# Cross attention's value products for blocks of four heads, in a post-norm decoder layer on eight cores

## The chip, the cores and the metric

One Trainium2 chip. The kernel runs on its 8 cores, one batch element on each, and no core talks to another. The metric is device time in microseconds (us) of the slowest core, the median of several executions.

## The reference

`x` and `ctx_4096` are 8 x 128 x 512, one 128 x 512 slice per core, in f32. Three sub-layers, each followed by `layernorm(x + ...)`: self attention (32 heads of 16, 8 key heads, rotary, causal), cross attention, and a linear layer with two of eight low-rank experts per row. The change touches cross attention alone:

```python
hidden = concatenate([context, latents], axis=1)            # 128 + 128 = 256 keys
q = (latents @ Wq).reshape(b, 128, 4, 8, 128)               # 32 heads of 128, in 4 groups
k = (hidden @ Wk).reshape(b, 256, 4, 128)
v = (hidden @ Wv).reshape(b, 256, 4, 128)
attn = softmax(einsum('bqhgd,bkhd->bhgqk', q, k) / sqrt(128))
out = einsum('bhgqk,bkhd->bqhgd', attn, v).reshape(b, 128, 4096)
return out @ Wo                                             # 4096 x 512
```

## The kernel before

Every engine has its own instruction list, written out by hand; order between engines is by semaphores that count up. Products that need f32 accuracy are split: an operand is rounded to the `fp32r` type ("high") and the remainder is kept beside it ("low"), and three products stand in for one (high x high, high x low, low x high).

**Weights.** A stream of 1 MB blocks n = 0, 1, ... comes in by DMA to `raw` (4 slots). Block 0 is cross attention's key weights, 1 the value weights; the query weights of head block b are n = 2, 3, 4, 6, 8, 10, 12, 14 (`q_block`) and the output weights n = 5, 7, 9, 11, 13, 15, 16, 17 (`o_block`). Each block is four pieces of 128 x 512. ScalarE rounds a piece into `wh` (`weights_high`, recorded at L778, the line of the helper `copy`), GpSimd subtracts into `wl` (L362). `wh` and `wl` have 6 slots, so ScalarE, ahead of the first piece of block n, waits until block n - 6 has been used for the last time: `act.wait_ge(*LAST_USE(n - SPLITS))` (L793). For an output block that is `xout_done, 2 * b + 2`, which counts units whose output product is done. So n = 17 waits for the last use of n = 11, the output weights of head block 3: for `xout_done` = 8, units 0 to 7.

**Cross attention.** 32 heads are 8 blocks b of four heads (`HB`), and 16 units u of two heads; unit u belongs to block u // 2. A loop over u = 0 to 15 is called "step u" below. In a step TensorE runs, in this order:

1. in even steps the transposes of the next block's queries (`transpose_queries`),
2. the scores of unit u + 1 (`cross_scores`, six products of 256 columns),
3. the transposes of unit u's probabilities (`cross_transpose`, four; waits for `xp_normed`),
4. half of the query projection of block u // 2 + 2, while there is one (six products of 512 columns),
5. `cross_outs(OUT_HALVES[u])`: so many heads of the output product, in order (three products of 512 columns for each head, into bank `XY`),
6. `cross_values(u)`: six products of 256 columns into bank `XO`. It waits for `xpt_hi` of unit u (ScalarE's rounding of the transposed probabilities, `cross_pt_high`), and for `xo_split` of the unit before, since `XO` is one bank.

The loop starts with step 0 without scores. The last steps differ a little: step 15 runs two heads of output ahead, the sum with x1 (`add_x1`) and the last three heads after its value products.

VectorE in step u: `split_out(u - 1)` (rounds `XO` into `xoh`, subtracts into `xol`), `cross_max(u + 1)`, in even steps `queries_low`, `cross_pt_low(u)`, `cross_norm(u + 1)`. ScalarE in step u: in even steps `queries_high`, then `cross_pt_high(u)`, `cross_exp(u + 1)`, in odd steps `queries_copy`, then **four pieces of weights** (`weights_high(2)` twice). ScalarE has rounded 22 pieces before step 0, and step u brings block n = 7 + u, so step 10 brings n = 17, the last.

```python
OUT_SLOTS = 4
OUT_HALVES = [0] + [2] * 6 + [1] * 5 + [3] * 3 + [1]
```

Summed up, `OUT_HALVES` has put out 15 heads by the end of step 9 and 16 heads (units 0 to 7) by the end of step 10.

Of the kernel before, what the change touches and what calls it, by code (L numbers as in the profile page):

```python
# [17 lines left out]
F32 = mybir.dt.float32  # L18
F32R = mybir.dt.float32r
# [7 lines left out]
P = 128  # L27
B, T, D = 8, 128, 512
C = D // P
# [11 lines left out]
HB = 4  # L41
QBLOCKS = XH // HB
BLOCK_G = XH // XG // HB
# [5 lines left out]
ER = E * R  # L49
# [3 lines left out]
BIAS_ROWS = 3  # L53
# [13 lines left out]
def o_block(b):  # L67
    return 5 + 2 * b if b < QBLOCKS - 2 else 2 + QBLOCKS + b
# [5 lines left out]
AG = ER + E  # L74
RAWS, SPLITS = 4, 6
EARLY = 4
OUT_SLOTS = 4
OUT_HALVES = [0] + [2] * 6 + [1] * 5 + [3] * 3 + [1]
X1_STEP = NU - 4


def decoder(nc, x, xt_in, context, sa_wq, sa_wkv, sa_wo, stream, lora, base_b, table, out):
    with ExitStack() as ctx:
        def sbuf(name, shape, dt=F32, scope=ctx):
            return scope.enter_context(nc.sbuf_tensor(name, shape, dt))

        def sem(name):
            return ctx.enter_context(nc.semaphore(name))
# [23 lines left out]
        cx_raw = sbuf("cx_raw", [P, C, T])  # L112
# [3 lines left out]
        kraw = sbuf("kraw", [P, D])  # L116
        kh = sbuf("kh", [P, XG, KEYS], F32R)
        kl = sbuf("kl", [P, XG, KEYS], F32R)
        vh = sbuf("vh", [P, 2, XG, XD], F32R)
        vl = sbuf("vl", [P, 2, XG, XD], F32R)  # L120
# [24 lines left out]
        xa = ExitStack()  # L145
        wh += [sbuf(f"wh{i}", [P, C, D], F32R, xa) for i in range(EARLY, SPLITS)]
        wl += [sbuf(f"wl{i}", [P, C, D], F32R, xa) for i in range(EARLY, SPLITS)]
        qraw = sbuf("qraw", [P, D], F32, xa)
        xqh = sbuf("xqh", [P, 2, HB, T], F32R, xa)
        xql = sbuf("xql", [P, 2, HB, T], F32R, xa)  # L150
        xp = sbuf("xp", [P, 2, 2, KEYS], F32, xa)
        xpth = sbuf("xpth", [P, 2, 2, 2 * T], F32R, xa)
        xptl = sbuf("xptl", [P, 2, 2, 2 * T], F32R, xa)
        xoh = sbuf("xoh", [P, OUT_SLOTS, 2 * T], F32R, xa)
        xol = sbuf("xol", [P, OUT_SLOTS, 2 * T], F32R, xa)
        xmax = sbuf("xmax", [P, 2, 2], F32, xa)
        xsum = sbuf("xsum", [P, 2, 2, 2], F32, xa)
        bias = sbuf("bias", [BIAS_ROWS, D], F32, xa)
        bias_hi = sbuf("bias_hi", [BIAS_ROWS, D], F32R, xa)
        bias_lo = sbuf("bias_lo", [BIAS_ROWS, D], F32, xa)  # L160
        bias_rows = sbuf("bias_rows", [BIAS_ROWS, D], F32R, xa)
        kept = sbuf("kept", [BIAS_ROWS, 1], F32, xa)
        spread = sbuf("spread", [P, 3], F32, xa)
        std_cols = sbuf("std_cols", [P, BIAS_ROWS], F32R, xa)
        std_rows = sbuf("std_rows", [BIAS_ROWS, T], F32R, xa)
        lw = sbuf("lw", [P, T], F32, xa)
        x2t = sbuf("x2t", [P, C, T], F32, xa)
        wlow = sbuf("wlow", [P, ER], F32, xa)
        top = sbuf("top", [P, 8], F32, xa)
        topi = sbuf("topi", [P, 8], U32, xa)  # L170
        topf = sbuf("topf", [P, TOPK], F32, xa)
# [28 lines left out]
        xpt_ready, xpt_hi, xpt_split = sem("xpt_ready"), sem("xpt_hi"), sem("xpt_split")  # L200
        xo_ready, xo_hi, xo_split, xout_done = (sem(n) for n in ("xo_ready", "xo_hi", "xo_split", "xout_done"))
# [15 lines left out]
        XS, XPT, XO, XQT, XQ, XY = bank[0:2], bank[2:4], bank[4], bank[5], bank[6], bank[7]  # L217
# [30 lines left out]
        def raw_count(n):  # L248

            return 16 * (n // RAWS + 1)  # L250

        HALVES = [slice(a * (D // 2), (a + 1) * (D // 2)) for a in range(2)]

# [21 lines left out]
        def piece_no(n, j):  # L275
            return n * C + j + 1
# [52 lines left out]
        def _(pool):  # L329
# [37 lines left out]
            pool.tensor_tensor(flat(cxl[:]), x1[:], flat(cxh[:]).bitcast(F32), ALU.subtract).then_inc(x1p_split, 1)  # L367

            pool.wait_ge(raw_in[BASE % RAWS], raw_count(BASE))
            for c in range(C):  # L370
                skip = base_rows(c)[:, c * P:(c + 1) * P]
# [17 lines left out]
        def _(pe):  # L389
# [9 lines left out]
            def run(o, ops, first=True, last=True):  # L399
                for i, (l, r) in enumerate(ops):  # L400
                    mm = pe.matmul(o, l, r, start=(first and i == 0), stop=(last and i == len(ops) - 1),  # L401
                                   skip_group_check=True)
                return mm
# [171 lines left out]
            def project_queries(b, halves=(0, 1)):  # L575
                n = q_block(b)
                for half in halves:
                    pe.wait_ge(w_split, piece_no(n, 2 * half + 1))
                    if half == 0:
                        if b == 0:  # L580
                            pe.wait_ge(x1_split, 2)
                            pe.wait_ge(at_copied, C)
                        else:
                            pe.wait_ge(xq_copied, b)
                    mm = run(XQ[:], times_block(xth, xtl, n, range(2 * half, 2 * half + 2)), half == 0, half == 1)
                    if half == 1:
                        mm.then_inc(xq_done, 1)
# [28 lines left out]
                    .then_inc(xpt_ready, 1)  # L616

            def cross_values(u):
                g = u // 2 // BLOCK_G
                pe.wait_ge(xpt_hi, u + 1)  # L620
                if u >= 1:
                    pe.wait_ge(xo_split, u)
                ops = []
                for s in range(2):
                    ops += [(vl[:, s, g, :], xpth[:, u % 2, s, :]), (vh[:, s, g, :], xpth[:, u % 2, s, :])]
                run(XO[:, 0:2 * T], ops, True, False)
                pe.wait_ge(xpt_split, u + 1)
                run(XO[:, 0:2 * T], [(vh[:, s, g, :], xptl[:, u % 2, s, :]) for s in range(2)], False, True)\
                    .then_inc(xo_ready, 1)

            def cross_out(u, heads=(0, 1)):

                n, slot = o_block(u // 2), u % OUT_SLOTS
                pe.wait_ge(xo_hi, u + 1)
                if u % 2 == 0:
                    pe.wait_ge(w_split, piece_no(n, C - 1))
                high, low = [], []
                for j in heads:
                    cols, h = slice(j * T, (j + 1) * T), 2 * (u % 2) + j
                    high += [(xoh[:, slot, cols], wl[n % SPLITS][:, h, :]), (xoh[:, slot, cols], wh[n % SPLITS][:, h, :])]  # L640
                    low += [(xol[:, slot, cols], wh[n % SPLITS][:, h, :])]
                run(XY[:], high, (u, heads[0]) == (0, 0), False)
                pe.wait_ge(xo_split, u + 1)
                mm = run(XY[:], low, False, (u, heads[-1]) == (NU - 1, 1))
                if heads[-1] == 1:
                    mm.then_inc(xout_done, 1)
# [9 lines left out]
            def cross_outs(count):  # L656

                while count:
                    u, j = divmod(next(next_half), 2)
                    if j == 0 and count >= 2:  # L660
                        next(next_half)
                        cross_out(u)
                        count -= 2
                    else:
                        cross_out(u, (j,))
                        count -= 1
# [52 lines left out]
            for u in range(NU):  # L719
                b = u // 2 + 2  # L720
# [10 lines left out]
                if b < QBLOCKS:  # L731
                    project_queries(b, (u % 2,))
                cross_outs(OUT_HALVES[u])
                cross_values(u)
# [5 lines left out]

            pe.wait_ge(xpt_split, NU)
            pe.wait_ge(raw_in[LORA % RAWS], raw_count(LORA))
            pe.wait_ge(base_skip, C)
            warm_up(WARM_NORM, IDLE)
# [29 lines left out]
        def _(act):  # L774
            pieces = iter(ACT_PIECES)

            def copy(o, i, scale=1.0):
                return act.activation(o, i, ACT.Copy, scale=scale)  # L778
# [90 lines left out]

            def cross_pt_high(u):  # L870
                act.wait_ge(xpt_ready, u + 1)
                if u >= 2:
                    act.wait_ge(xo_ready, u - 1)
                copy(xpth[:, u % 2], XPT[u % 2][:, :].rearrange("p (s n) -> p s n", s=2)).then_inc(xpt_hi, 1)

            brought = iter(range(6))

# [57 lines left out]
            for u in range(NU):  # L935
                b = u // 2 + 2
# [38 lines left out]
        def _(dve):  # L975
# [8 lines left out]
            def low(o, whole, high):  # L984
                return dve.tensor_tensor(o, whole, high.bitcast(F32), ALU.subtract)  # L985
# [146 lines left out]

            def cross_pt_low(u):
                dve.wait_ge(xpt_hi, u + 1)
                low(xptl[:, u % 2], XPT[u % 2][:, :].rearrange("p (s n) -> p s n", s=2), xpth[:, u % 2]).then_inc(xpt_split, 1)

            def split_out(u):
                dve.wait_ge(xo_ready, u + 1)
                if u >= OUT_SLOTS:
                    dve.wait_ge(xout_done, u - OUT_SLOTS + 1)  # L1140
                dve.tensor_copy(xoh[:, u % OUT_SLOTS], XO[:, 0:2 * T]).then_inc(xo_hi, 1)  # L1141
                dve.wait_ge(xo_hi, u + 1)
                low(xol[:, u % OUT_SLOTS], XO[:, 0:2 * T], xoh[:, u % OUT_SLOTS]).then_inc(xo_split, 1)

# [35 lines left out]
            cross_norm(0)  # L1182
            cross_max(1)
            cross_pt_low(0)
            queries_low(1)
            cross_norm(1)
            for u in range(1, NU):
                split_out(u - 1)
                if u + 1 < NU:
                    cross_max(u + 1)  # L1190
                if u % 2 == 0 and u // 2 + 1 < QBLOCKS:
                    queries_low(u // 2 + 1)
                cross_pt_low(u)
                if u + 1 < NU:
                    cross_norm(u + 1)
# [85 lines left out]
```

## Time and profile before

| | |
|---|---|
| median of 3 runs | 137.56 us (137.48 to 137.56) |
| the profiled execution | 137.4 us, of it the span of its slowest core (core 4) 135.6 us |
| spans of the 8 cores | 134.5 to 135.6 us |
| mean granted TensorE clock of the cores | 0.987 to 0.998 |
| busy share of the span | PE 95%, GpSimd 78%, ScalarE 70%, VectorE 64% |

PE is TensorE's products, PEld its weight loads (they run beside the products), DVE VectorE, ACT ScalarE, POOL GpSimd. A product's row has its start and a duration that runs on into the next product's; how long a product occupies TensorE is read from start to start. An engine's row ends with the idle time ahead of it and what ended that. In the chain that ended last, each piece is followed back to what released it. Step 2 of cross attention starts at 58.40 us, step 10 at 95.05.

### The profile page before, as it was taken

What the parts mean: (1) busy time and instruction counts of PE and PEld (TensorE: products, weight loads), DVE (VectorE), ACT (ScalarE), POOL (GpSimd) and SP (SyncE); (2) the same over time, 40 slices, a digit from 0 to 9 for tenths busy, and PEclk for the clock granted to TensorE, in tenths of its full rate; (3) what the DMA queues carried; (4) which work ended last, traced back from release to release, by engine and by line L of the source; (5) the groups of instructions that cost most, each with busy time, mean ns of one, the idle gap of its engine ahead of it and who ended that gap; (6) DMA issues with size and microseconds to landing.
All of it is one profiled execution on the core that took longest, in us unless ns stands there. A gap on an engine that the chain in (4) does not pass through costs nothing.

```text
span 135.6 us, 2507 instructions; the slowest of 8 cores (134.5 to 135.6 us)
## 1 busy us (share of the span) xinstructions
PE 128.3 (95%) x846; PEld 104.8 (77%) x846; DVE 86.3 (64%) x209; ACT 95.1 (70%) x231; POOL 106.4 (78%) x109
## 2 busy tenths in 40 slices
PE   7989999999999999999999999999999999999940
PEld 1776776657888889899899889988999888875820
DVE  0044978567322468877777586798878978537752
ACT  3002997877898899998886986999985544605261
POOL 7000599989999999999999999999999999940000
PEclk9999999999999999999999999999999999999996
DMA  3879999999764764674774674584585000000002
GB/s 88 243 173 180 266 355 274 329 336 256 297 186 159 288 196 167 256 215 140 268 234 157 227 254 147 225 263 138 217 302 175 1 0 0 0 5 0 0 0 77
DMA packets 5682, 24.06 MB, mean 177 GB/s; under 512 B 675, under 2 KB 1955, under 8 KB 3366
## 3 DMA queue, kind: packets, MB, share of 16 engines
q1 hardware_dynamic: 5382, 23.75, 54.5%
q10 hardware_dynamic: 288, 0.15, 0.4%
q8 instruction: 7, 0.11, 0.3%
q14 instruction: 5, 0.04, 0.1%
HBM read 23.64 MB, written 0.26 MB: 176 GB/s over the span
## 4 chain that ended last, share of the span: by engine, by line
PE 91%; DVE 5%; issue 1%; ACT 1%; DVEq 0%
PE bank L401 58%; PE bank L392 13%; PE bank L501 3%; PE bank L423 3%; PE bank L759 3%; PE bank L479 2%; PE bank L528 2%; PE bank L416 2%; PE bank L468 2%; PE bank L447 1%; DVE stats L1054 1%; PE bank L752 1%; DVE share_of L1045 1%; PE bank L440 1%; PE bank L765 1%
## 5 line engine op out<-in xcount | busy, mean ns | idle before, releaser
L362 POOL TENSOR_TENSOR wl<-raw,wh 128x512 fp32r<-128x512 f32 x72 | 90.3, 1320 | 1.0 <-ACT wh L778 0.6
L778 ACT ACTIVATE wh<-raw 128x512 fp32r<-128x512 f32 x66 | 36.7, 632 | 1.4 <-DMA raw<-in_stream 0.8
L778 ACT ACTIVATE xpth<-bank 128x512 fp32r<-128x512 f32 x16 | 9.6, 601 | 11.4 <-PE bank L392 11.4
L401 PE MATMUL bank<-wh,xtl 128*128 128x512 f32 x40 | 17.0, 426 | 0.0
L401 PE MATMUL bank<-wl,xth 128*128 128x512 f32 x40 | 15.7, 393 | 0.0
L401 PE MATMUL bank<-wh,xth 128*128 128x512 f32 x40 | 15.7, 393 | 0.0
L1129 DVE TENSOR_SCALAR xp<-bank,xsum 128x256 f32<-128x256 f32 x32 | 14.0, 480 | 0.6
L866 ACT ACTIVATE bank<-bank,xmax 128x256 f32<-128x256 f32 x32 | 14.3, 450 | 0.0
L1120 DVE TENSOR_REDUCE xmax<-bank 128x2 f32<-128x512 f32 x16 | 11.0, 686 | 3.7 <-PE bank L401 3.7
L985 DVE TENSOR_TENSOR xptl<-bank,xpth 128x512 fp32r<-128x512 f32 x16 | 11.0, 687 | 3.2 <-ACT xpth L778 3.1
L401 PE MATMUL bank<-wl,xoh 128*128 128x512 f32 x32 | 12.9, 402 | 0.0
L401 PE MATMUL bank<-wh,xoh 128*128 128x512 f32 x32 | 12.5, 390 | 0.0
L1141 DVE CAST xoh<-bank 128x256 fp32r<-128x256 f32 x16 | 6.8, 423 | 7.3 <-PE bank L401 7.2
L401 PE MATMUL bank<-wh,xol 128*128 128x512 f32 x32 | 10.7, 390 | 0.0
L392 PE MATMUL bank<-ident,xp 128*128 128x128 f32 x64 | 9.7, 274 | 0.0
L401 PE MATMUL bank<-kh,xql 128*128 128x256 f32 x32 | 9.5, 297 | 0.0
L401 PE MATMUL bank<-kh,xqh 128*128 128x256 f32 x32 | 9.1, 284 | 0.0
L351 POOL CAST cxh<-cx_raw 128x512 fp32r<-128x512 f32 x1 | 0.6, 616 | 10.8 <-DMA cx_raw<-in_context 10.8
L401 PE MATMUL bank<-kl,xqh 128*128 128x256 f32 x32 | 9.0, 283 | 0.0
L812 ACT ACTIVATE probs<-bank,smax 128x128 f32<-128x128 f32 x32 | 8.9, 377 | 0.1
L401 PEld LDWEIGHTS bank<-wh,xth 128*128 128x128 f32 x40 | 7.5, 188 | 1.8
L881 ACT ACT_TABLE_LOAD x6 | 7.7, 1283 | 1.3 <-PEq L1274 1.2
(159 smaller groups left out, 287.9 us busy)
## 6 DMA issues: line engine op xcount, KB each, us to landing
raw<-in_stream SPq DMA_DIRECT2D x17, 1024.0 KB, 6.2
raw<-in_stream SPq DMA_DIRECT2D x4, 512.0 KB, 11.5
wq<-in_wq SPq DMA_DIRECT2D x4, 256.0 KB, 4.0
wo<-in_wo SPq DMA_DIRECT2D x1, 1024.0 KB, 11.5
raw<-in_lora SPq DMA_DIRECT2D x1, 528.0 KB, 3.9
wkv<-in_wkv SPq DMA_DIRECT2D x2, 256.0 KB, 5.7
xt<-in_xt SPq DMA_DIRECT2D x1, 256.0 KB, 3.7
cx_raw<-in_context SPq DMA_DIRECT2D x1, 256.0 KB, 6.1
```

Of the source, the lines that this page charges most:

```text
L362: pool.tensor_tensor(piece(wl, n, j), piece(raw, n, j), piece(wh, n, j).bitcast(F32), ALU.subtract).then_inc(w_split, 1)
L392: last = pe.transpose(dst[:, j * P:(j + 1) * P], s, ident[:])
L401: mm = pe.matmul(o, l, r, start=(first and i == 0), stop=(last and i == len(ops) - 1), skip_group_check=True)
L423: mm = pe.matmul(QB[a][:, 0:D // 2], xt[:, c, :], wq[:, a, c, :], start=(c == 0), stop=(c == C - 1), skip_group_check=True)
L778: return act.activation(o, i, ACT.Copy, scale=scale)
L812: last = act.activation(probs[:, g % 2, i, :], SC[g % len(SC)][:, i * T:(i + 1) * T], ACT.Exp, bias=smax[:, g % len(SC), i:i + 1])
L866: last = act.activation(s, s, ACT.Exp, bias=xmax[:, u % 2, j:j + 1], accum_out=xsum[:, u % 2, 0, j:j + 1])
L881: act.activation(unread[:, i:i + 1], eps[:], function)
L985: return dve.tensor_tensor(o, whole, high.bitcast(F32), ALU.subtract)
L1120: dve.tensor_reduce(xmax[:, u % 2, :], XS[u % 2][:, :].rearrange("p (j k) -> p j k", j=2), AX_X, ALU.max, negate=True).then_inc(xmax_set, 1)
L1129: last = dve.tensor_scalar(xp[:, u % 2, j, :], XS[u % 2][:, j * KEYS:(j + 1) * KEYS], xsum[:, u % 2, 1, j:j + 1], None, ALU.mult)
L1141: dve.tensor_copy(xoh[:, u % OUT_SLOTS], XO[:, 0:2 * T]).then_inc(xo_hi, 1)
```

## The change

Value products are made once for a block of four heads, in the odd step, with 512 columns; the last block (b = 7, `WHOLE`) still in two steps of 256 columns. `xpth`, `xptl`, `xoh` and `xol` are laid out by block, `XO` is split by one copy and one subtraction of 512 columns, and the semaphores of `XO` count value steps (9 of them) in place of units. The list `OUT_HALVES` is changed so that a block's output is not asked for before its value products. To make room in memory, `bias_lo`, `x2t`, `lw` and `wlow` now lie over buffers that are dead by then. `xout_done` still counts units, and ScalarE's program around `weights_high` is unchanged.

```diff
-OUT_SLOTS = 4
-OUT_HALVES = [0] + [2] * 6 + [1] * 5 + [3] * 3 + [1]
+OUT_SLOTS = 2
+OUT_HALVES = [0] * 2 + [2] * 6 + [1] * 4 + [3] * 2 + [4, 1]
+WHOLE = QBLOCKS - 1
...
-        xpth = sbuf("xpth", [P, 2, 2, 2 * T], F32R, xa)
-        xptl = sbuf("xptl", [P, 2, 2, 2 * T], F32R, xa)
-        xoh = sbuf("xoh", [P, OUT_SLOTS, 2 * T], F32R, xa)
-        xol = sbuf("xol", [P, OUT_SLOTS, 2 * T], F32R, xa)
+        xpth = sbuf("xpth", [P, 2, 2, HB * T], F32R, xa)
+        xptl = sbuf("xptl", [P, 2, 2, HB * T], F32R, xa)
+        xoh = sbuf("xoh", [P, OUT_SLOTS, HB * T], F32R, xa)
+        xol = sbuf("xol", [P, OUT_SLOTS, HB * T], F32R, xa)
...
+        def unit(u):
+            return slice((u % 2) * 2 * T, (u % 2 + 1) * 2 * T)
+        def value_steps(u):
+            return u // 2 + 1 if u // 2 < WHOLE else WHOLE + u - 2 * WHOLE + 1
...
             def cross_values(u):
-                g = u // 2 // BLOCK_G
+                b, g = u // 2, u // 2 // BLOCK_G
+                if b < WHOLE and u % 2 == 0:
+                    return
+                cols = slice(0, HB * T) if b < WHOLE else unit(u)
+                o = XO[:, 0:cols.stop - cols.start]
                 pe.wait_ge(xpt_hi, u + 1)
-                if u >= 1:
-                    pe.wait_ge(xo_split, u)
+                if b >= 1:
+                    pe.wait_ge(xo_split, value_steps(u) - 1)
                 ops = []
                 for s in range(2):
-                    ops += [(vl[:, s, g, :], xpth[:, u % 2, s, :]), (vh[:, s, g, :], xpth[:, u % 2, s, :])]
+                    ops += [(vl[:, s, g, :], xpth[:, b % 2, s, cols]), (vh[:, s, g, :], xpth[:, b % 2, s, cols])]
...
             def cross_out(u, heads=(0, 1)):
-                n, slot = o_block(u // 2), u % OUT_SLOTS
-                pe.wait_ge(xo_hi, u + 1)
+                n, slot = o_block(u // 2), u // 2 % OUT_SLOTS
+                pe.wait_ge(xo_hi, value_steps(u))
...
             def cross_pt_high(u):
                 act.wait_ge(xpt_ready, u + 1)
-                if u >= 2:
-                    act.wait_ge(xo_ready, u - 1)
-                copy(xpth[:, u % 2], XPT[u % 2][:, :].rearrange("p (s n) -> p s n", s=2)).then_inc(xpt_hi, 1)
+                if u // 2 >= 2:
+                    act.wait_ge(xo_ready, u // 2 - 1)
+                copy(xpth[:, u // 2 % 2, :, unit(u)], XPT[u % 2][:, :].rearrange("p (s n) -> p s n", s=2)).then_inc(xpt_hi, 1)
...
             def split_out(u):
-                dve.wait_ge(xo_ready, u + 1)
-                if u >= OUT_SLOTS:
-                    dve.wait_ge(xout_done, u - OUT_SLOTS + 1)
-                dve.tensor_copy(xoh[:, u % OUT_SLOTS], XO[:, 0:2 * T]).then_inc(xo_hi, 1)
+                b = u // 2
+                if b < WHOLE and u % 2 == 0:
+                    return
+                cols = slice(0, HB * T) if b < WHOLE else unit(u)
+                src, slot = XO[:, 0:cols.stop - cols.start], b % OUT_SLOTS
+                dve.wait_ge(xo_ready, value_steps(u))
+                if b >= OUT_SLOTS:
+                    dve.wait_ge(xout_done, 2 * (b - OUT_SLOTS + 1))
+                dve.tensor_copy(xoh[:, slot, cols], src).then_inc(xo_hi, 1)
```

## Rows read from the trace of the kernel before

**Rows 1.** The page's chain that ended last: shares of the span by engine.

```profile
PE 91%; DVE 5%; issue 1%; ACT 1%; DVEq 0%
```

**Rows 2.** TensorE's timeline, steps 2 and 3: start us, us, engine, line, operation, out<-in.

```profile
58.40 0.60 PE L392 MATMUL bank<-ident,qraw 128*128 128x128 f32 x4
58.75 0.36 PE L401 MATMUL bank<-kh,xql 128*128 128x256 f32 x1
59.55 0.60 PE L392 MATMUL bank<-ident,xp 128*128 128x128 f32 x4
59.91 0.48 PE L401 MATMUL bank<-wh,xtl 128*128 128x512 f32 x1
...
61.38 0.39 PE L401 MATMUL bank<-wl,xoh 128*128 128x512 f32 x1
...
62.74 0.28 PE L401 MATMUL bank<-xpth,vl 128*128 128x256 f32 x1
...
63.45 0.28 PE L401 MATMUL bank<-kh,xql 128*128 128x256 f32 x1
...
64.17 0.60 PE L392 MATMUL bank<-ident,xp 128*128 128x128 f32 x4
```

**Rows 3.** Timeline of all engines, steps 0 and 1.

```profile
52.52 0.68 DVE L985 TENSOR_TENSOR xql<-bank,xqh 128x512 fp32r<-128x512 f32 x1
...
52.91 0.28 PE L401 MATMUL bank<-xpth,vl 128*128 128x256 f32 x1
...
53.51 0.88 DVE L1129 TENSOR_SCALAR xp<-bank,xsum 128x256 f32<-128x256 f32 x2
53.62 0.28 PE L401 MATMUL bank<-kh,xql 128*128 128x256 f32 x1
...
54.44 0.66 PE L392 MATMUL bank<-ident,xp 128*128 128x128 f32 x4
```

**Rows 4.** ScalarE's timeline, from step 10's weight pieces into step 11.

```profile
98.97 2.20 ACT L778 ACTIVATE wh<-raw 128x512 fp32r<-128x512 f32 x4 [0.54 <-PE bank L401]
101.07 0.58 ACT L778 ACTIVATE xpth<-bank 128x512 fp32r<-128x512 f32 x1
...
102.45 0.60 ACT L778 ACTIVATE qraw<-bank 128x512 f32<-128x512 f32 x1
```

**Rows 5.** TensorE's timeline: end of step 10's output, and step 11's value products.

```profile
98.48 0.39 PE L401 MATMUL bank<-wh,xol 128*128 128x512 f32 x1
...
102.65 0.28 PE L401 MATMUL bank<-xpth,vl 128*128 128x256 f32 x1
```

**Rows 6.** Groups of instructions by form: 512-column work on VectorE (busy us, mean ns).

```profile
L985 DVE TENSOR_TENSOR xptl<-bank,xpth 128x512 fp32r<-128x512 f32 x16 | 11.0, 687 | 3.2 <-ACT xpth L778 3.1
```

**Rows 7.** VectorE's timeline: start of step 3, and an even step (6).

```profile
63.65 0.42 DVE L1141 CAST xoh<-bank 128x256 fp32r<-128x256 f32 x1 [0.84 <-PE bank L401]
...
79.10 0.69 DVE L1120 TENSOR_REDUCE xmax<-bank 128x2 f32<-128x512 f32 x1 [0.27 <-PE bank L401]
...
81.28 0.88 DVE L1129 TENSOR_SCALAR xp<-bank,xsum 128x256 f32<-128x256 f32 x2
```

**Rows 8.** GpSimd's timeline: its subtractions of weight pieces.

```profile
29.02 82.69 POOL L362 TENSOR_TENSOR wl<-raw,wh 128x512 fp32r<-128x512 f32 x66 [0.57 <-ACT wh L778]
```

**Rows 9.** TensorE's timeline: the last products of core 1, then of core 0.

```profile
128.88 0.50 PE L770 MATMUL bank<-bias_rows,std_rows 3*128 3x256 f32 x2
...
128.62 0.50 PE L770 MATMUL bank<-bias_rows,std_rows 3*128 3x256 f32 x2
```

**Rows 10.** Busy time by stretch, core 1, core 0; granted clock third from last.

```profile
131.00:132.00 1.00, 0.00 (x0) 0.00 (x0) 0.93 (x5) 0.32 (x1) 0.00 (x0) 0.58 0.00 0
...
134.00:135.00 1.00, 0.00 (x0) 0.00 (x0) 0.00 (x0) 0.00 (x0) 0.00 (x0) 0.51 0.00 0
```

**Rows 11.** TensorE's timeline: its first products, of 512 columns.

```profile
0.78 2.72 PE L416 MATMUL bank<-const-bfloat16-1.0 128*1 128x512 bf16 x6 [0.78 <-PEq L1274]
3.43 1.46 PE L468 MATMUL bank<-maskb,identb 128*128 128x512 bf16 x3
```

More of the change, by code:

```diff
@@ L159, in decoder @@
         bias_hi = sbuf("bias_hi", [BIAS_ROWS, D], F32R, xa)
-        bias_lo = sbuf("bias_lo", [BIAS_ROWS, D], F32, xa)
+        bias_lo = cx_raw[0:BIAS_ROWS, :, :].rearrange("p c t -> p (c t)")
         bias_rows = sbuf("bias_rows", [BIAS_ROWS, D], F32R, xa)
@@ L165, in decoder @@
         std_rows = sbuf("std_rows", [BIAS_ROWS, T], F32R, xa)
-        lw = sbuf("lw", [P, T], F32, xa)
-        x2t = sbuf("x2t", [P, C, T], F32, xa)
-        wlow = sbuf("wlow", [P, ER], F32, xa)
+        x2t = qraw[:, :].rearrange("p (c t) -> p c t", c=C)
+        lw, wlow = kraw[:, 0:T], kraw[:, T:2 * T]
         top = sbuf("top", [P, 8], F32, xa)
@@ L618, in cross_values @@
             def cross_values(u):
-                g = u // 2 // BLOCK_G
+                b, g = u // 2, u // 2 // BLOCK_G
[3 more added lines that the diff above has]
+                o = XO[:, 0:cols.stop - cols.start]
                 pe.wait_ge(xpt_hi, u + 1)
-                if u >= 1:
-                    pe.wait_ge(xo_split, u)
+                if b >= 1:
+                    pe.wait_ge(xo_split, value_steps(u) - 1)
                 ops = []
                 for s in range(2):
-                    ops += [(vl[:, s, g, :], xpth[:, u % 2, s, :]), (vh[:, s, g, :], xpth[:, u % 2, s, :])]
-                run(XO[:, 0:2 * T], ops, True, False)
+                    ops += [(vl[:, s, g, :], xpth[:, b % 2, s, cols]), (vh[:, s, g, :], xpth[:, b % 2, s, cols])]
+                run(o, ops, True, False)
                 pe.wait_ge(xpt_split, u + 1)
-                run(XO[:, 0:2 * T], [(vh[:, s, g, :], xptl[:, u % 2, s, :]) for s in range(2)], False, True)\
-                    .then_inc(xo_ready, 1)
+                run(o, [(vh[:, s, g, :], xptl[:, b % 2, s, cols]) for s in range(2)], False, True).then_inc(xo_ready, 1)
             def cross_out(u, heads=(0, 1)):
-                n, slot = o_block(u // 2), u % OUT_SLOTS
-                pe.wait_ge(xo_hi, u + 1)
+                n, slot = o_block(u // 2), u // 2 % OUT_SLOTS
+                pe.wait_ge(xo_hi, value_steps(u))
                 if u % 2 == 0:
@@ L638, in cross_out @@
                 for j in heads:
-                    cols, h = slice(j * T, (j + 1) * T), 2 * (u % 2) + j
+                    h = 2 * (u % 2) + j
+                    cols = slice(h * T, (h + 1) * T)
                     high += [(xoh[:, slot, cols], wl[n % SPLITS][:, h, :]), (xoh[:, slot, cols], wh[n % SPLITS][:, h, :])]
@@ L642, in cross_out @@
                 run(XY[:], high, (u, heads[0]) == (0, 0), False)
-                pe.wait_ge(xo_split, u + 1)
+                pe.wait_ge(xo_split, value_steps(u))
                 mm = run(XY[:], low, False, (u, heads[-1]) == (NU - 1, 1))
@@ L1134, in cross_pt_low @@
                 dve.wait_ge(xpt_hi, u + 1)
-                low(xptl[:, u % 2], XPT[u % 2][:, :].rearrange("p (s n) -> p s n", s=2), xpth[:, u % 2]).then_inc(xpt_split, 1)
+                b = u // 2
+                low(xptl[:, b % 2, :, unit(u)], XPT[u % 2][:, :].rearrange("p (s n) -> p s n", s=2), xpth[:, b % 2, :, unit(u)])\
+                    .then_inc(xpt_split, 1)
             def split_out(u):
-                dve.wait_ge(xo_ready, u + 1)
-                if u >= OUT_SLOTS:
-                    dve.wait_ge(xout_done, u - OUT_SLOTS + 1)
-                dve.tensor_copy(xoh[:, u % OUT_SLOTS], XO[:, 0:2 * T]).then_inc(xo_hi, 1)
-                dve.wait_ge(xo_hi, u + 1)
-                low(xol[:, u % OUT_SLOTS], XO[:, 0:2 * T], xoh[:, u % OUT_SLOTS]).then_inc(xo_split, 1)
+                b = u // 2
+                if b < WHOLE and u % 2 == 0:
[6 more added lines that the diff above has]
+                dve.tensor_copy(xoh[:, slot, cols], src).then_inc(xo_hi, 1)
+                dve.wait_ge(xo_hi, value_steps(u))
+                low(xol[:, slot, cols], src, xoh[:, slot, cols]).then_inc(xo_split, 1)
             dve.wait_ge(made, 6)
```

## The prediction

> **What bounds the kernel now.** I read the chain that ended last first: 91% of the span is TensorE's own products, and the rest lies almost wholly in the last sub-layer and the first 25 us [rows 1]. So in cross attention TensorE is the bound, and a change there is worth what it takes out of TensorE's list, less any wait that it opens. Then TensorE's timeline, for the price of each piece of a step, from start to start [rows 2]: query transposes 58.40 to 58.75, 0.35 us; scores 0.80 behind them (58.75 to 59.55), 0.72 in odd steps (63.45 to 64.17); probability transposes 0.36; half a query projection 1.47; two heads of output 1.36 (61.38 to 62.74), so one head 0.68; value products of a unit 0.71 (62.74 to 63.45). Last the timelines of VectorE and ScalarE, for when what TensorE waits for is ready.
>
> **What it removes from TensorE.** Seven blocks have 6 products of 512 columns in place of 12 of 256. Twelve cost 2 x 0.71 = 1.42 us. Six of 512 aren't in the trace with these operands; the nearest are the six of the output, 1.36, and of the query projection, 1.47, which holds a slow first product behind transposes [rows 2]. Bounds: 0.06 saved to 0.05 lost for a block. I take 1.38, near the output's, as no transposes stand ahead of the value products: 0.04 x 7 = **0.3 us saved** (0.4 saved to 0.4 lost). The Trainium skill ("TensorE: Matmul & The Clock Gate", "Back-to-back issue gap") gives a product, besides its columns, a fixed 2.5 ns: 42 fewer would by that save an estimated 0.1 us; the rows put the pair of 256s 11 ns over the 512, 0.4 us in all. The weight loads lie beside the products, so halving them gives nothing more. VectorE's split becomes two passes of 512 columns at 0.69 [rows 6] in each even step; VectorE isn't the bound, so that gives nothing by itself, but it comes ahead of the maximum for the next probabilities.
>
> **What it moves: steps 0 and 1.** Before, unit 0's value products (52.91 to 53.62) lie where TensorE would wait: the second probabilities are normed only at 53.51 + 0.88 = 54.39, and their transposes start at 54.44 [rows 3]. The norm hangs on work that the change doesn't touch. Without these products TensorE gets to the scores at 52.91, waits for `xql` (53.20), runs them in 0.72 and waits until the same 54.44. The 0.71 us of products come later instead, where nothing is idle: **0.7 lost**. (If another step were waiting for something, it could be 0.)
>
> **Even steps.** With T as the end of the value products' slot, VectorE starts on them at T + 0.20 (63.45 to 63.65) [rows 7]. The split of 512 takes 2 x 0.69 + 0.04; the maximum follows; from its start to the end of the norm are 3.06 us (79.10 to 81.28 + 0.88), with two subtractions of 512 columns between [rows 7]. So probabilities u + 1 are ready at T + 4.65. TensorE, which has no value products in that step now, asks for them after 0.35 + 0.80 + 0.36 + 1.47 + 1.36 + 0.72 = T + 5.06 while the step has two heads of output (steps 2 to 6): cover of 0.4. In steps 8 and 10 it has one head, T + 4.38: it **waits 0.27 us twice, 0.5**. (If the maximum slips in ahead, 0; if VectorE's passes of 512 take longer, up to 1.)
>
> **The wait that matters: n = 17.** ScalarE may bring the last output weights once 16 heads are out (`xout_done` = 8). By the old list that is at the end of step 10's output; by the new list (0, 0, six twos, four ones) the sum is 12 after step 7 and reaches 16 in step 11. ScalarE's list has n = 17's four pieces in step 10. Before, it already waited for that output, 0.54 us, and started at 98.97, 0.49 after the last output product started [rows 4, 5]. This cost nothing, as step 11's value products needed ScalarE only at 102.65 and it was through with pieces and rounding at 101.07 + 0.58 [rows 4, 5]. After, ScalarE stands at these pieces from the end of step 10's exponentials through the whole of step 11's scores, transposes, projection and output. Behind the waiting instruction are queued, in order: four pieces, `cross_pt_high(11)`, the exponentials of unit 12, the query copy of block 7. And TensorE, directly behind the output that releases ScalarE, asks for `cross_pt_high(11)`. With T as the end of the output's slot (its last product starts at T - 0.23): ScalarE starts at T + 0.26, the four pieces take 2.10 (98.97 to 101.07), the rounding 0.58, the semaphore 0.05 (as 54.39 to 54.44). **TensorE stands still 2.99 us.** That is no estimate of a cover but an order in the lists: it can't be 0; bounds 2.7 to 3.2.
>
> After it, the exponentials of unit 12 and the query copy follow on ScalarE; the copy starts 1.38 behind the rounding (101.07 to 102.45) and takes 0.60 [rows 4], so it ends 1.40 + 0.05 after TensorE got its value operands, whose six products take 1.38: **0.1** wait ahead of step 12's query transposes. VectorE gets to the split of 512 only after the late norm of unit 12, which ends about 0.6 after the value products; split and chain then take 1.42 + 3.0, so unit 13's probabilities come 5.1 after them. TensorE asks for them after 0.1 + 0.35 + 0.80 + 0.36 + 2.12 (three heads behind transposes) + 0.72 = 4.45: **0.6**. In step 14 the chain has over a microsecond of cover, in step 15 about 0.1, so I count nothing there; `split_out`'s waits on `xout_done` are met by the old and the new list.
>
> GpSimd doesn't shift: it subtracts without a break, 1.25 us a piece [rows 8], and n = 17's pieces are its last four, from about 29.02 + 62 x 1.25 = 106.7; ScalarE is through at about 105. SP's queue waits on GpSimd alone. If GpSimd came up sooner, its wait would be ScalarE's delay, not on the path until step 15.
>
> **Sum at full clock.** -0.3 + 0.7 + 0.5 + 3.0 + 0.1 + 0.6 = +4.6. The profiled execution took 137.4, so 142.0; the median of the runs is 0.16 above it: 142.2.
>
> **The clock.** TensorE idle in the middle is new. Rows show what idleness does at the end: core 1's last product ends at 129.38 and its clock falls to half at about 131.16 (0.58 as the mean of that microsecond), 1.8 us later; core 0's ends at 129.12 and falls at 134.0, 4.9 later; these are the first and the last of eight cores, and three of the eight fell within the 3.0 us that the stall lasts [rows 9, 10]. At half speed a product of 512 columns takes 0.45 (2.72 for 6), and at the start it took TensorE until about 4.7, 3.9 us of work, to leave it [rows 11]. So a core that falls works at half speed for 2 to 4 us and loses 1 to 2, of which the 0.7 of waits behind the stall are cover: 0.3 to 1.3 net, and the time is that of the slowest core, whose spans differ by 1.1 anyhow. With three in eight for each core it is unlikely that none falls. I take **+0.7**: 142.9. The Trainium skill ("TensorE: Matmul & The Clock Gate", "Why this matters for your kernels") asks that bursts of products aren't parted by idle gaps, since the clock then returns to half; by it the sum is the 142.9, without it the 142.2.
>
> **Rivals.** (a) Forecast: stall and a fallen clock on some core, 142.4 to 143.8, likeliest 142.9: 0.55. (b) The stall, but the clock holds where it counts (the tail's idle time isn't like a gap with weight loads queued): 142.2: 0.26. (c) ScalarE's wait isn't on the path, because the units are released sooner than I count; then only steps 0, 1, 8, 10 cost: 137.56 - 0.3 + 0.7 + 0.5 = 138.5: 0.12. Against it: the row of the old wait shows the count. (d) Faster: TensorE's list is all that counts, because every operand is there before TensorE asks. Its place is the norm chain and ScalarE's pieces; its price -0.3, so 137.3; it decides if ScalarE's pieces end before step 11's output does and VectorE's chain in even steps is under 4.4 us. The timelines speak against both: 0.07, half of it within 0.2%.
>
> **How the numbers follow.** About 0.2% (0.28 us) is what a measurement of this kernel can tell from no change. Faster 0.03 and same 0.04 are (d); slower 0.93 is (a), (b) and (c). The range, 141.3 to 144.0, holds (a) and (b) with their unknown terms (-0.7 to +0.4 in the value products and even steps, 0.3 to 1.3 of clock), and leaves out (c) and (d).
>
> **What would show it.** TensorE idle for 3 us ahead of step 11's value products, released by ScalarE's `xpth`, and ahead of that a wait of about 4 us on ScalarE at `wh`, released by TensorE; value products of 512 columns 0.23 apart; idle 0.3 before the probability transposes of steps 9 and 11, and 0.6 in 13; step 1's transposes where they were; a granted clock of 0.5 behind the stall on some cores. If ScalarE's last pieces start before step 11's output, the main term is wrong.

## The result, and the profile after

Median 142.88 us (142.54 to 143.31, 4 runs) against 137.56 us: ratio 1.0374, 95% interval 1.0327 to 1.0421. The profiled execution took 143.31 us, the span of its slowest core (core 3) being 141.5 us; before, 137.4 and 135.6. Some executions fall into a slow state, which is some per cent longer whatever the kernel; all ratios and times below are of the others.

The chain that ended last, by engine, is the answer to [rows 1]. TensorE's share has fallen from 91% to 78%. The 9% of DMA are a weight load at the start of this execution, which differs from one execution to the next; ScalarE's share has risen from 1% to 4%.

```profile
PE 78%; DMA 9%; DVE 4%; ACT 4%; issue 1%; SPq 1%; ACTq 0%; DVEq 0%
```

TensorE's timeline on core 3: start us, us, engine, line, operation, out<-in, and in brackets the idle time ahead and what ended it.

```profile
53.09 0.40 PE L409 MATMUL bank<-wh,xth 128*128 128x512 f32 x1
53.67 0.39 PE L409 MATMUL bank<-kh,xql 128*128 128x256 f32 x1 [0.18 <-DVE xql L997]
...
91.23 0.28 PE L409 MATMUL bank<-kh,xqh 128*128 128x256 f32 x1
91.43 0.66 PE L400 MATMUL bank<-ident,xp 128*128 128x128 f32 x4
...
94.00 0.39 PE L409 MATMUL bank<-xpth,vl 128*128 128x512 f32 x1
...
95.37 0.60 PE L400 MATMUL bank<-ident,qraw 128*128 128x128 f32 x4
...
102.17 0.39 PE L409 MATMUL bank<-wh,xol 128*128 128x512 f32 x1
105.37 0.73 PE L409 MATMUL bank<-xpth,vl 128*128 128x512 f32 x1 [2.82 <-ACT xpth L790]
105.91 0.63 PE L409 MATMUL bank<-xpth,vh 128*128 128x512 f32 x1
106.33 0.63 PE L409 MATMUL bank<-xpth,vl 128*128 128x512 f32 x1
```

There is one large hole, ahead of step 11's value products. The last output product starts at 102.17 and holds TensorE 0.23 (the pitch of its like in [rows 5]), to 102.40; the first value product starts at 105.37: 2.97 us, and ScalarE's `xpth` ends them. Before, these products followed the output without a hole. Behind it products of 512 columns are 0.42 to 0.43 apart (105.91 to 106.33) where 0.23 is usual: the clock.

ScalarE on core 3 shows why `xpth` was late. It answers to [rows 4].

```profile
98.46 0.21 ACT L878 ACTIVATION_READ_ACCUMULATOR bank<-bank,xmax 128x1 f32 x1
102.65 2.19 ACT L790 ACTIVATE wh<-raw 128x512 fp32r<-128x512 f32 x4 [3.99 <-PE bank L409]
104.75 0.57 ACT L790 ACTIVATE xpth<-bank 128x512 fp32r<-128x512 f32 x1
...
106.12 0.60 ACT L790 ACTIVATE qraw<-bank 128x512 f32<-128x512 f32 x1
```

From 98.66 to 102.65 it stood at n = 17's pieces, where before it stood 0.54 us. The wait ended 0.25 behind the end of step 11's output; then came four pieces, the rounding, and only then TensorE. The Trainium skill ("PSUM — Partial Sum Buffer", "Engine vs sequencer instructions") calls ScalarE's queue a strict first-in-first-out; the trace agrees, with the rounding of step 11 held 3.99 us behind pieces that nothing in step 11 reads.

VectorE on core 3, around step 10, answers to [rows 6, 7]:

```profile
95.57 0.69 DVE L1160 CAST xoh<-bank 128x512 fp32r<-128x512 f32 x1 [0.71 <-PE bank L409]
...
96.90 0.68 DVE L1132 TENSOR_REDUCE xmax<-bank 128x2 f32<-128x512 f32 x1
...
98.90 0.88 DVE L1141 TENSOR_SCALAR xp<-bank,xsum 128x256 f32<-128x256 f32 x2
```

The split of 512 has its forecast size. The granted clock stands third from last in a table by stretch; core 3, behind the hole:

```profile
105.00:106.00 1.00, 0.63 (x2) 0.54 (x3) 0.65 (x1) 1.00 (x4) 1.00 (x2) 0.73 0.89 338
106.00:107.00 1.00, 1.00 (x4) 0.81 (x3) 0.74 (x4) 0.72 (x3) 1.00 (x2) 0.50 0.05 17
...
108.00:109.00 1.00, 1.00 (x6) 0.96 (x5) 0.69 (x1) 0.00 (x0) 1.00 (x2) 0.56 0.00 0
109.00:110.00 1.00, 1.00 (x12) 1.00 (x10) 0.89 (x2) 0.60 (x1) 1.00 (x2) 1.00 0.00 0
```

The clock falls about half way through the microsecond from 105 (a mean of 0.73 between 1.0 and 0.5) and is back at about 108.9: 3.4 us at 1.2 GHz instead of 2.4. GpSimd subtracts on without a break [rows 8]:

```profile
98.17 14.97 POOL L370 TENSOR_TENSOR wl<-raw,wh 128x512 fp32r<-128x512 f32 x12
```

The spans of all cores and their mean clocks show one core that did not fall (core 0) and one that fell longer (core 2):

```profile
core 0: 138.8 us, clock 0.995
...
core 2: 141.4 us, clock 0.974
core 3: 141.5 us, clock 0.981
```

Since cores start their work at different times, I measure a **stretch** on each core: from step 0's probability transposes to the sum with x1, which holds the changed code and nothing of the run's start or end. Core 0 before:

```profile
49.48 0.60 PE L392 MATMUL bank<-ident,xp 128*128 128x128 f32 x4
53.28 0.66 PE L392 MATMUL bank<-ident,xp 128*128 128x128 f32 x4
...
117.83 0.40 PE L401 MATMUL bank<-cxl,identr 128*128 128x512 f32 x1
```

and core 0 after:

```profile
49.94 0.60 PE L400 MATMUL bank<-ident,xp 128*128 128x128 f32 x4
53.73 0.66 PE L400 MATMUL bank<-ident,xp 128*128 128x128 f32 x4 [0.22 <-DVE xp L1141]
...
110.05 0.28 PE L409 MATMUL bank<-kh,xqh 128*128 128x256 f32 x1
110.43 0.65 PE L400 MATMUL bank<-ident,xp 128*128 128x128 f32 x4
...
122.20 0.40 PE L409 MATMUL bank<-cxl,identr 128*128 128x512 f32 x1
```

Before it is 117.83 - 49.48 = 68.35 us (68.35 to 68.42 on all eight). After it is 72.26 on core 0, 73.36 to 73.65 on six cores, 74.77 on core 2. So +3.9 us at full clock, and 1.1 to 2.5 more for a fallen clock.

### The profile page after: what moved, and what is told of

It is laid out like the page before. It is cut to its first block, busy times and chain, and to the rows that moved or that the text cites. A ratio compares the mean times of both kernels' runs of the same rounds, so it can differ in the third digit from the quotient of the medians.

```text
span 141.5 us, 2394 instructions; the slowest of 8 cores (138.8 to 141.5 us)
## 1 busy us (share of the span) xinstructions
PE 130.3 (92%) x804; PEld 103.3 (73%) x804; DVE 84.1 (59%) x195; ACT 95.5 (68%) x231; POOL 106.2 (75%) x109
## 4 chain that ended last, share of the span: by engine, by line
PE 78%; DMA 9%; DVE 4%; ACT 4%; issue 1%; SPq 1%; ACTq 0%; DVEq 0%
PE bank L409 55%; PE bank L400 12%; DMA wkv<-in_wkv 9%; PE bank L509 3%; PE bank L771 2%; PE bank L536 2%; PE bank L487 2%; ACT wh L790 1%; DVE stats L1066 1%; PE bank L764 1%; PE bank L448 1%; DVE share_of L1057 1%; ACT xpth L790 1%; ACT bank L878 1%; PE bank L777 1%
## 5 line engine op out<-in xcount | busy, mean ns | idle before, releaser
L1160 DVE CAST xoh<-bank 128x512 fp32r<-128x512 f32 (+1 forms) x9 | 5.7, 632 | 8.9 <-PE bank L409 8.8
L409 PE MATMUL bank<-xpth,vl 128*128 128x512 f32 (+1 forms) x18 | 7.1, 397 | 2.8 <-ACT xpth L790 2.8
```

What stands on the lines that cost most here:

```text
L1160: dve.tensor_copy(xoh[:, slot, cols], src).then_inc(xo_hi, 1)
```

## The experiments

**The list alone.** The kernel before, with only the new `OUT_HALVES`. If the list makes the stall, it is all here; if the wide value products do, it is gone.

```diff
-OUT_HALVES = [0] + [2] * 6 + [1] * 5 + [3] * 3 + [1]
+OUT_HALVES = [0] * 2 + [2] * 6 + [1] * 4 + [3] * 2 + [4, 1]
```

> The kernel before with nothing changed but the list OUT_HALVES, which is set to the new one; value products stay by unit with 256 columns. Theory A (ScalarE's last weight pieces wait for output that the new list puts into step 11, and the rounding that step 11's value products need is queued behind them): the same stall of 3.0 us ahead of step 11's value products, a fallen clock behind it, about 141.5 us (140.8 to 142.3); steps 0 and 1 cost nothing here. Theory B (the 512-column split and the late value products cost the time, the list is harmless): 137.6 us.

Measured: ratio 1.0347 (1.0291 to 1.0402), 142.6 us in the profiled execution. ScalarE on core 2:

```profile
101.67 2.19 ACT L778 ACTIVATE wh<-raw 128x512 fp32r<-128x512 f32 x4 [4.49 <-PE bank L401]
```

TensorE on core 2:

```profile
101.18 0.39 PE L401 MATMUL bank<-wh,xol 128*128 128x512 f32 x1
104.39 0.58 PE L401 MATMUL bank<-xpth,vl 128*128 128x256 f32 x1 [2.82 <-ACT xpth L778]
```

The same hole, 101.41 to 104.39, 2.98 us, without one wide product in the kernel. So the list makes the stall. The size was missed, for two reasons. Steps 0 and 1 did cost something: step 1 puts out no head now, so TensorE comes to step 2's query transposes before ScalarE's query copy is through. TensorE on core 2:

```profile
55.39 0.28 PE L401 MATMUL bank<-xpth,vl 128*128 128x256 f32 x1
...
56.42 0.66 PE L392 MATMUL bank<-ident,qraw 128*128 128x128 f32 x4 [0.16 <-ACT qraw L778]
```

Six value products of 256 columns take 0.71, to 56.10, and the transposes start 0.32 later. And the clock fell on all eight cores. The stretch is 73.2 to 74.5; less 68.36, the stall of 2.98 and this 0.32, an estimated 1.5 to 2.3 is the fall's on seven cores and 2.9 on core 2, more than I had given it.

**ScalarE's order.** The changed kernel, with n = 17's four pieces moved behind step 11's rounding and copies, everything else kept. This takes the cause away and leaves the list.

```diff
-                weights_high(2)
-                weights_high(2)
+                if u != NU - 6:
+                    weights_high(2)
+                    weights_high(2)
```

> The changed kernel with ScalarE's four pieces of block n = 17 moved from step 10 to step 11, behind that step's rounding, exponentials and query copy; all else as changed. Theory A: the stall and the fallen clock go; left are -0.4 for the products, +0.7 in steps 0 and 1 and +0.2 of waits in steps 9 and 11: 138.1 us (137.8 to 138.4). Theory B: over 141 us, as value products, split and list are as in the changed kernel.

Measured: ratio 1.0017 (0.9975 to 1.0059), 137.88 to 138.11 us; the stretch is 68.93 to 68.98. ScalarE on core 7:

```profile
101.67 0.60 ACT L790 ACTIVATE qraw<-bank 128x512 f32<-128x512 f32 x1
102.41 2.20 ACT L790 ACTIVATE wh<-raw 128x512 fp32r<-128x512 f32 x4
```

TensorE on core 7:

```profile
101.92 0.39 PE L409 MATMUL bank<-wh,xol 128*128 128x512 f32 x1
102.15 0.39 PE L409 MATMUL bank<-xpth,vl 128*128 128x512 f32 x1
```

The pieces still start 0.26 behind the output's end (102.15 to 102.41), but nobody waits for them: the value products follow the output by 0.23. Two guarded lines give back 72.26 - 68.96 = 3.3 us of the stretch at full clock (the stall, and the waits behind it) and the clock. What is left, 68.96 - 68.38 = 0.6, is the rest of the change (steps 0 and 1, the waits of steps 9 and 11, less the saved products, below); in the time of the runs it can't be told from none.

**The list, sooner.** The same cause from the other side: ScalarE's order kept, but one head more put out in step 8, so that the sixteenth head is out in step 10 again.

```diff
-OUT_HALVES = [0] * 2 + [2] * 6 + [1] * 4 + [3] * 2 + [4, 1]
+OUT_HALVES = [0] * 2 + [2] * 6 + [2, 1, 1, 1] + [3, 2] + [4, 1]
```

> The changed kernel with the list 0, 0, six twos, then 2, 1, 1, 1 in steps 8 to 11, 3, 2 in steps 12 and 13, and 4, 1: 16 heads are out at the end of step 10, as in the kernel before; ScalarE's order as changed. Theory A: the stall and the fallen clock go, and so does the wait of step 9: 138.0 us (137.7 to 138.3). Theory B: over 141 us.

Measured: ratio 1.0021 (0.9977 to 1.0065), 137.81 to 138.26 us; the stretch is 68.79 to 68.86. Either end of the wait will do.

**The hole, filled.** To part the stall from the clock: the changed kernel with 12 idle bf16 products of 512 columns ahead of step 11's wait. They are added work whose result nobody reads.

```diff
+FILLED, FILL = 11, 12
...
+                if u == FILLED:
+                    pe.wait_ge(xo_split, value_steps(u) - 1)
+                    warm_up(FILL, XO)
                 pe.wait_ge(xpt_hi, u + 1)
```

> The changed kernel with 12 idle products of 512 columns (2.6 us of work at full clock, into the bank of the value products, overwritten by them) ahead of step 11's value products, where TensorE stands still for 3.0 us; the wait itself stays. If the clock falls because TensorE is idle, it stays at full speed behind the wait, and what the fall cost goes: 141.8 us (141.4 to 142.2). If the fall has another cause, or costs nothing in the end: 142.9 us.

Measured: ratio 1.0306 (1.0253 to 1.0359), 141.5 us profiled; the stretch is 72.20 to 72.27 on all eight cores. TensorE on core 3:

```profile
102.34 2.77 PE L425 MATMUL bank<-const-bfloat16-1.0 128*1 128x512 bf16 x12
105.24 0.50 PE L410 MATMUL bank<-xpth,vl 128*128 128x512 f32 x1
```

Core 3 by stretches of 2 us, the granted clock third from last:

```profile
104.00:106.00 2.00, 1.88 (x9) 0.92 (x7) 0.69 (x1) 2.00 (x8) 2.00 (x2) 1.00 0.13 51
106.00:108.00 2.00, 2.00 (x15) 1.73 (x14) 1.80 (x5) 1.20 (x3) 2.00 (x3) 1.00 0.00 0
```

The value products start no sooner, but the clock stays at 1.00, and every core now has the stretch that core 0 had in the changed kernel. So 3.9 us is the cost without the clock, and what other cores have above 72.26 is the clock's.

**Both again, side by side,** since the intervals of the two had touched.

> The changed kernel as it is, on the chip and in the rounds of the others: 142.9 us (142.5 to 143.3); the stretch 73.6 us on cores whose clock falls.

> The gap filled with idle products as in e4_gap_filled, beside after_again. If the fallen clock costs the difference of the stretches (73.6 to 72.2 on most cores), 1.2 to 1.5 us below after_again: 141.5 us. If the difference in the profiles was one of chance, as after_again.

Measured: the changed kernel 1.0379 (1.0301 to 1.0458), its stretch 72.22 to 72.28 on five cores and 73.5 to 73.65 on three; with the hole filled 1.0258 (1.0187 to 1.0329), 72.19 to 72.29 on all eight. The intervals still touch, but the times of all executions of the two, first and second measurement, don't: 141.23 to 142.49 with the hole filled, 142.54 to 143.86 without. How many cores fall differs from execution to execution of one kernel (seven, then three); that idle products prevent it held on 16 of 16 cores.

**Half of the stall.** Two of the four pieces moved, two left ahead of the rounding. This asks whether a shorter hole spares the clock.

```diff
                 weights_high(2)
-                weights_high(2)
+                if u != NU - 6:
+                    weights_high(2)
```

> The changed kernel with two of the four pieces of n = 17 left in step 10 and two moved behind step 11's rounding. Theory A: the stall shrinks by the two pieces, from 2.97 to 1.92 us, and no more; the stretch is 71.1 us at full clock. If the wait for the output were the price and not what is queued behind it, the stall stays at 3.0.

Measured: ratio 1.0306 (1.0228 to 1.0384). ScalarE on core 3:

```profile
101.83 1.15 ACT L790 ACTIVATE wh<-raw 128x512 fp32r<-128x512 f32 x2 [3.99 <-PE bank L409]
102.89 0.58 ACT L790 ACTIVATE xpth<-bank 128x512 fp32r<-128x512 f32 x1
...
104.74 1.16 ACT L790 ACTIVATE wh<-raw 128x512 fp32r<-128x512 f32 x2
```

TensorE on core 3:

```profile
101.34 0.39 PE L409 MATMUL bank<-wh,xol 128*128 128x512 f32 x1
103.52 0.50 PE L409 MATMUL bank<-xpth,vl 128*128 128x512 f32 x1 [1.79 <-ACT xpth L790]
```

The hole is 1.95 (101.57 to 103.52), one microsecond less, as two pieces are and as was expected; at full clock the stretch is 71.17 to 71.19 (cores 0 and 7). The other six cores fell all the same, to 72.56 to 72.68: 1.4 more. A hole two thirds as long saved its own third and nothing of the clock.

**The first block in two steps.** The order of ScalarE's list mended as above, and block 0 made unit by unit again, which should give back the 0.7 of steps 0 and 1.

```diff
+        def whole(b):
+            return 0 < b < WHOLE
...
-                if b < WHOLE and u % 2 == 0:
+                if whole(b) and u % 2 == 0:
                     return
```

> ScalarE's order as in e2_scalare_order, and block 0's value products in two steps of 256 columns again (only blocks 1 to 6 with 512). If step 0's value products had filled TensorE's wait for the second norm, putting them back gives 0.71 less one block's 0.06: from step 0's probability transposes to the sum with x1 68.3 us (68.95 in e2_scalare_order, 68.36 before), about 137.5 us, no different from before. If the 0.6 that e2_scalare_order is over the kernel before lies elsewhere (the 512-column split), it stays at 68.9 and 138.1 us.

Measured: ratio 1.0029 (0.9993 to 1.0065); the stretch is 68.70 to 68.79 where 68.3 was expected. A miss: 0.2 came back. TensorE, core 4:

```profile
56.20 0.28 PE L414 MATMUL bank<-xpth,vl 128*128 128x256 f32 x1
...
57.24 0.66 PE L405 MATMUL bank<-ident,qraw 128*128 128x128 f32 x4 [0.17 <-ACT qraw L795]
```

The value products of step 1 end at 56.20 + 0.71 = 56.91, and step 2's query transposes start at 57.24, released by ScalarE's query copy: 0.33 lost again. It is the wait of the list alone: step 1 puts out no head, so once its value products are short again, TensorE is at step 2 before ScalarE is. In the changed kernel the 1.37 of value products in step 1 cover it. I had followed the products back and not asked what was late next.

**Output in even steps.** On top of it, two heads in steps 8 and 10 and none in 9 and 11, so that the late probabilities of steps 9 and 11 are covered.

```diff
-OUT_HALVES = [0] * 2 + [2] * 6 + [1] * 4 + [3] * 2 + [4, 1]
+OUT_HALVES = [0] * 2 + [2] * 6 + [2, 0, 2, 0] + [3] * 2 + [4, 1]
```

> e5_block0_steps with two heads of output in steps 8 and 10 and none in 9 and 11 (the sum after step 11 is the same). The even steps then last longer than VectorE's chain of 4.4 us, so the waits of 0.09 ahead of the transposes of steps 9 and 11 go: 68.1 us for the stretch and 137.3 us, 0.2 below the kernel before. If nothing waits there, as e5_block0_steps.

Measured: ratio 1.0036 (1.0000 to 1.0073); the stretch is 68.50 to 68.60, 0.2 less than without. The difference is the expected one, but the 68.1 was missed, as it was counted from a first block of 68.3 that measured 68.7; in the times of the runs the 0.2 doesn't show.

**Output in step 1, too.** With block 0 in two steps its first unit is ready by step 1, so two heads can be put out there and fill the 0.33.

```diff
-OUT_HALVES = [0] * 2 + [2] * 6 + [2, 0, 2, 0] + [3] * 2 + [4, 1]
+OUT_HALVES = [0, 2, 2, 0] + [2] * 4 + [2, 0, 2, 0] + [4, 2] + [4, 1]
```

> e6_list_even with the list 0, 2, 2, 0, 2, 2, 2, 2, 2, 0, 2, 0, 4, 2, 4, 1: unit 0's output in step 1, where TensorE came too soon for the query copy of step 2 (0.2 us late in e5_block0_steps), and four heads in step 12, ahead of the late norm of step 13. If these two waits are what is left over the kernel before: 68.2 us from step 0's probability transposes to the sum with x1, 0.2 under the kernel before, which a time of the whole can just tell, 137.4 to 137.6 us. If not, 68.5 as in e6_list_even.

Measured: ratio 0.9965 (0.9934 to 0.9996), median 137.18 against 137.56 of the kernel before beside it; the stretch is 67.82 to 68.04. TensorE, core 6:

```profile
54.40 0.66 PE L405 MATMUL bank<-ident,xp 128*128 128x128 f32 x4
...
57.65 0.28 PE L414 MATMUL bank<-xpth,vl 128*128 128x256 f32 x1
58.36 0.60 PE L405 MATMUL bank<-ident,qraw 128*128 128x128 f32 x4
```

The query transposes now follow the value products by 0.71, their own length: the wait is gone, and the stretch is 0.3 under the 68.2 expected. This version is faster than both kernels, by little: 68.38 - 67.9 = 0.5 us of the stretch. Some 0.3 of it is the wide products of six blocks (0.05 each, below); the rest I have not followed to rows.

## Why the prediction came out as it did

The time was forecast as 142.9 and is 142.88, and the stall, its largest term, came in the forecast place and length. But two terms of the sum were mis-sized, in opposite directions, and their errors nearly cancelled: the waits of steps 9, 11 and 13 came out 0.64 smaller, the clock's price 0.7 larger. That the total came within 0.02 is luck; on its separate terms the prediction was less good.

| term | forecast | measured | from |
|---|---|---|---|
| wide products, seven blocks | -0.3 | -0.4 | 94.00 to 95.37: 1.37 for six, against 2 x 0.71 = 1.42 |
| steps 0 and 1 | +0.7 | +0.7 | core 0: 49.94 to 53.73 is 3.79, before 3.80, less 0.71 of products |
| waits of steps 9 and 11 | +0.5 | +0.2 | 91.23 + 0.12 to 91.43, 0.08; step 11's is like it |
| stall of step 11 | +3.0 | +2.97 | 102.40 to 105.37 |
| step 12 | +0.1 | +0.1 | core 0: the first value product behind the hole takes 0.33, not 0.23; the query transposes don't wait |
| step 13, full clock | +0.6 | +0.26 | core 0: 110.05 + 0.12 to 110.43 |
| **sum at full clock** | **+4.6** | **+3.9** | stretch of core 0; of all cores with the hole filled |
| clock | +0.7 | +1.4 | core 3: 73.63 - 72.26 (1.1 to 2.5 by core) |

(0.12 is the pitch of products of 256 columns, a sixth of the 0.72 in [rows 2].)

- **What bounds it, and the stall.** Right, in place, releaser, length and order of what was queued. The list alone makes it, ScalarE's order alone or the list's sooner sixteenth head removes it. Rival (c), that the wait isn't on the path, and rival (d), faster, fell with the 2.97.
- **Steps 0 and 1.** Right, shown by the transposes of step 1 standing where they were. The forecast put the lost products "where nothing is idle"; two experiments qualify that: the list opens a wait of 0.32 ahead of step 2, which the late products covered; giving them back uncovered it, and only with output in step 1 was it filled.
- **Even steps: the failed step.** The prediction had "probabilities u + 1 are ready at T + 4.65" (its own terms, 0.20 + 1.42 + 3.06, give 4.68). With T = 95.37, the norm ends at 98.90 + 0.88 = 99.78, T + 4.41. Two things made it early. From the start of the maximum to the end of the norm it took 2.88, not the 3.06 read from step 6 [rows 7]; and the maximum began 1.53 after T, where 0.20 + 1.42 = 1.62 was counted. The waits were 0.1 where 0.27 was forecast, and the same chain made step 13's wait 0.26 in place of 0.6. A difference of two lengths of over 4 us, each good to 0.1 or 0.2, doesn't carry a term of 0.27.
- **The clock: the other failed step.** "Three of the eight fell within the 3.0 us" let a core's clock fall only while TensorE stands still. Three did: on cores 2, 5 and 7 it fell ahead of the first value product. But on cores 1, 3, 4 and 6 it fell 0.1 to 0.7 us after TensorE was back at work, which the count had left out. So seven of eight fell, all eight with the list alone, and in the repeated execution three, all of them after TensorE was back. The price was too small as well. A fallen core lost 1.1 to 2.5 of the stretch, mostly beyond the 0.3 to 1.3 forecast; the time at half speed, 3.4 us on core 3, lay in the forecast's 2 to 4, but the rows behind the stall hold less wait to hide it in, since the 0.7 that I had counted as cover measured 0.36. The Trainium skill ("TensorE: Matmul & The Clock Gate", "Why this matters for your kernels") warns of idle gaps between bursts of products; the runs agree, and the filled hole shows that the gap is the cause.
- **GpSimd.** No shift, as forecast.
- **Rival (b),** that the clock holds, was what core 0 did, and five cores of eight in the repeated execution. For the slowest core it never decided, since each execution shown had a core that fell. Without the clock the stretch is +3.9, so the time would have been some 137.56 + 3.9 = 141.5, close to the measured ratios with the hole filled, not the rival's 142.2.

The profiled execution is 0.4 above the median. Its core 3 came to step 0 at 51.05, 1.1 later than core 0 (49.94), for reasons ahead of the changed code, and its clock fell as well.

## What to carry to other kernels

When the order of one engine's work changes, go through every wait on a counter that this work feeds, and see what is queued behind the waiting instruction on its own list: here a wait for buffers that nobody needed soon stood ahead of a 0.58 us rounding that TensorE needed at once, and either a later place in ScalarE's list or a sooner count freed it. Price a hole in TensorE's work as the hole plus a chance of a fallen clock on the slowest of all cores, which cost a further 1.1 to 2.5 us here. Products taken out of a step whose engine waits anyway save nothing, and those put back may uncover the next wait.

## What was not expected of the hardware

- The clock can fall after TensorE is back at work: on core 1 the first value product started at 104.92, the granted clock of the microsecond from 104 was 1.00, that from 105 was 0.75, and that from 106 was 0.50. With the list alone it came latest on core 7: first product at 103.80, 1.00 in the microsecond from 104, 0.90 from 105, 0.50 from 106, so about 2.0 us after.
- On core 2 it fell during the hole (0.68 in the microsecond from 103) and stayed at 0.50 until about 110.2, with TensorE busy for all of each microsecond from 105 on: nearly 7 us at half, twice core 3's. The same kernel on another core at the same time had no fall at all.
- A hole of 1.95 us felled six of eight cores, one of 2.97 us seven in one execution and three in another. Behind the shorter hole, too, the clock fell only after TensorE was back, 0.2 to 1.3 us on all six. In these runs the shorter hole wasn't the safer one.
